# A gated attention layer with a quantised FFN: the FFN's three matrix products made from seven half-block products each

## The diff under test

A product of a matrix in 2 x 2 blocks takes eight half-block products; the change takes seven (Strassen's scheme), of sums and differences of the blocks.

- GpSimd loads the cast weights and makes seven combinations of the four blocks of each of the three matrices, 512 columns each, and stores them to HBM.
- DVE makes seven combinations of x for each pair of token blocks in `x_combine`, split into high and low f16 parts.
- Gate and up run as 24 groups in a tile (gate and up in turn) of seven products, each of four chunks by two matmuls of 256 columns. ACT and DVE add the seven products into four blocks in SBUF (`put_c`, `blocks`). PE goes on with group g once the blocks of group g - 2 are finished.
- `hidden` and `low_h` on DVE, three sums on GpSimd and casts on ACT make seven combinations of h in high and low parts.
- Down runs as seven products of 512 columns, added up into `y_sb` by ACT and DVE.
- `wo` no longer stays in SBUF; it is loaded in each tile through the same ring of five buffers as the FFN's weights. The second buffers of the head pair lie over the FFN's blocks, so the second pair of the next tile is loaded after the tile's last product.

```diff
+    sc_wgu = nc.dram_tensor("sc_wgu", [NJ, 2, 7, 128, 512], F16).ap()
+    sc_wd = nc.dram_tensor("sc_wd", [7, NJ, 128, 512], F16).ap()
...
+        c4 = over([(f"c4_{i}", [128, 4, 256], F32) for i in range(4)])
+        (y_sb,) = over([("y_sb", [128, 4, 2, 512], F32)])
+        kp1, vp1 = tb("kp1", [128, NKT, 2, 128], F16), tb("vp1", [128, NKT, 128])
...
+    GU = ((2, 0, 0, 0, 0, 5), (4, 0, 1, 0, 1, 2), (5, 0, 2, 3, 0, 6), (3, 0, 3, 1, 0, 1),
+          (1, 1, 0, 2, 0, 0), (7, 1, 1, 0, 0, 4), (6, 1, 2, 1, 1, 3))
+    DN = ((2, 0, 1), (4, 2, 6), (3, 4, 5), (7, 0, 3), (6, 2, 2), (5, 6, 0), (1, 4, 4))
+    GRP = ((2, 0), (2, 1), (1, 0), (1, 1), (0, 0), (3, 0), (0, 1), (3, 1))
...
+        if c == 1 and m >= 1:
+            e.wait_ge(sg_mul, 8 * m)
...
+        for n in range(3 * NJ):
+            w, j = n // NJ, n % NJ
+            e.wait_ge(k_full, 2 * (1 + n * 5 // 6))
+            if n >= 1:
+                e.wait_ge(wc_done, n)
+            e.dma_start(out=wa[:], in_=(wg_h, wu_h, wd_h)[w][j].rearrange("k p e -> p k e")).then_inc(wa_in, 16)
+            e.wait_ge(wa_in, 16 * (n + 1))
+            if n >= 1:
+                e.wait_ge(st_w, 16 * n)
+            b0, b1, b2, b3 = (wa[:, 0, 0:512], wa[:, 0, 512:1024], wa[:, 1, 0:512], wa[:, 1, 512:1024])
+            if w < 2:
+                e.tensor_tensor(out=wc[:, 0, :], in0=b2, in1=b3, op=ALU.add)
+                e.tensor_copy(out=wc[:, 1, :], in_=b3)
+                e.tensor_tensor(out=wc[:, 2, :], in0=b0, in1=b1, op=ALU.add)
+                e.tensor_copy(out=wc[:, 3, :], in_=b0)
+                e.tensor_tensor(out=wc[:, 4, :], in0=b0, in1=b3, op=ALU.add)
+                e.tensor_tensor(out=wc[:, 5, :], in0=b1, in1=b3, op=ALU.subtract)
+                e.tensor_tensor(out=wc[:, 6, :], in0=b2, in1=b0, op=ALU.subtract).then_inc(wc_done, 1)
...
+        def x_combine(i):
+            b11, b21 = xnT[0][:, 0:4, :], xnT[0][:, 4:8, :]
+            b12, b22 = xnT[1][:, 0:4, :], xnT[1][:, 4:8, :]
             if i >= 2:
+                e.wait_ge(st_x, 32 * (i // 2))
+            g = [gp[:, 0:512], gp[:, 512:1024]]
+            g4 = [x.rearrange("p (c t) -> p c t", t=128) for x in g]
+            for k, (s0, s1) in ((0, ((b11, b22, ALU.add), (b12, b22, ALU.subtract))),
+                                (2, ((b21, b11, ALU.subtract), (b11, b12, ALU.add))),
+                                (4, ((b21, b22, ALU.add), None))):
+                n = 1 if s1 is None else 2
+                settle()
+                for h, t in enumerate((s0, s1)[:n]):
+                    step(e.tensor_tensor(out=g4[h], in0=t[0], in1=t[1], op=t[2]))
+                settle()
+                step(e.tensor_copy(out=xs_h[:, k:k + n, :], in_=gp[:, 0:512 * n].rearrange("p (k e) -> p k e", k=n)))
+                settle()
+                step(e.tensor_sub(out=xs_l[:, k:k + n, :], in0=gp[:, 0:512 * n].rearrange("p (k e) -> p k e", k=n),
+                                  in1=xs_h[:, k:k + n, :]))
...
+        def slot_load(r):
+            p, k = r % NR, r % NSLOT
+            if r >= NR:
+                slot_free(r - NR)
+            if k < 2 * NGU:
+                g = k // 2
+                n0, n1 = (0, 4) if k % 2 == 0 else (4, 7)
+                e.dma_start(out=wr[p][:, 0:n1 - n0, :], in_=sc_wgu[g // 2, g % 2, n0:n1].rearrange("k p e -> p k e")
+                            ).then_inc(w_in[p], 16)
...
+            for k in range(NR):
+                slot_load(NSLOT * m + k)
             if m + 1 < NT:
                 pair_load(e, NCH * (m + 1))
+            for k in range(NR, NSLOT):
+                slot_load(NSLOT * m + k)
+            if m + 1 < NT:
                 pair_load(e, NCH * (m + 1) + 1)
...
+                h = c4[2 + j % 2]
+                e.wait_ge(h_done, n + 1)
+                if n >= 1:
+                    e.wait_ge(hh_done, n)
+                    e.wait_ge(h_split, n)
+                e.tensor_tensor(out=s5[:, 2, :], in0=h[:, 1, :], in1=h[:, 0, :], op=ALU.subtract)
+                e.tensor_tensor(out=s5[:, 3, :], in0=h[:, 2, :], in1=h[:, 3, :], op=ALU.subtract)
+                e.tensor_tensor(out=s5[:, 4, :], in0=h[:, 0, :], in1=h[:, 3, :], op=ALU.add).then_inc(s3_done, 1)
...
-                for i in range(NCH):
-                    e.matmul(PS(gb), wg_sb[p][:, i, :], xh[:, :, i, :], start=(i == 0), stop=False)
-                    mm = e.matmul(PS(gb), wg_sb[p][:, i, :], xl[:, :, i, :], start=False, stop=(i == NCH - 1))
-                mm.then_inc(ga_full, 1)
...
+            for g in range(NGU):
+                n = NGU * m + g
+                if g == 0:
+                    e.wait_ge(p_done, u1)
+                elif g == 1:
+                    e.wait_ge(f_evac, NCH * (m + 1))
+                else:
+                    e.wait_ge(c_step, 8 * (n - 1))
+                for k, (t, part, i, bank, half, xi) in enumerate(GU):
+                    r = NSLOT * m + 2 * g + part
+                    if i == 0:
+                        e.wait_ge(w_in[r % NR], 16 * (r // NR + 1))
+                    if k == 5:
+                        e.wait_ge(c_step, 8 * n + 1)
+                    elif k == 6:
+                        e.wait_ge(c_step, 8 * n + 3)
+                    o0 = 512 * (4 * (g % 2) + bank) + 256 * half
+                    for c in range(4):
+                        cs = slice(128 * c, 128 * c + 128)
+                        e.matmul(ps[:, o0:o0 + 256], wr[r % NR][:, i, cs], xh[:, :, xi, cs],
+                                 start=(c == 0), stop=False)
+                        mm = e.matmul(ps[:, o0:o0 + 256], wr[r % NR][:, i, cs], xl[:, :, xi, cs],
+                                      start=False, stop=(c == 3))
+                    mm.then_inc(m_done, 1)
...
+            for k, (t, bank, hi) in enumerate(DN):
+                for s in range(2):
+                    if k == 0:
+                        e.wait_ge(wo_evac, 8 * m + 4)
+                    elif k == 2:
+                        e.wait_ge(wo_evac, 8 * m + 8)
+                    elif k == 3:
+                        e.wait_ge(ya_step, 8 * m + 2 + 2 * s)
+                    elif k == 4:
+                        e.wait_ge(yd_step, 16 * m + 1 + s)
+                    elif k == 6:
+                        e.wait_ge(yd_step, 16 * m + 3 + s)
+                    for q in range(3):
+                        r = NSLOT * m + 2 * NGU + 8 + 3 * k + q
+                        if s == 0:
+                            e.wait_ge(w_in[r % NR], 16 * (r // NR + 1))
+                        for i in range(4):
+                            j = 4 * q + i
+                            e.matmul(PS(bank + s), hh[:, j, hi, 128 * s:128 * s + 128], wr[r % NR][:, i, :],
+                                     start=(j == 0), stop=False)
+                            mm = e.matmul(PS(bank + s), hl[:, j, hi, 128 * s:128 * s + 128], wr[r % NR][:, i, :],
+                                          start=False, stop=(j == NJ - 1))
+                        if q == 2:
+                            mm.then_inc(dn_full, 1)
+                        elif s == 1:
+                            mm.then_inc(dn_used, 1)
...
+        def blocks(m, g):
+            n = NGU * m + g
+            c = c4[2 * (g % 2) + (g // 2) % 2]
+            o0 = 512 * 4 * (g % 2)
+            m7, m4 = ps[:, o0:o0 + 256], ps[:, o0 + 256:o0 + 512]
+            m3, m6 = ps[:, o0 + 512:o0 + 768], ps[:, o0 + 768:o0 + 1024]
+            m1, m5 = ps[:, o0 + 1024:o0 + 1280], ps[:, o0 + 1536:o0 + 1792]
+            def add(blk, x, op=ALU.add):
+                e.tensor_tensor(out=c[:, blk, :], in0=c[:, blk, :], in1=x, op=op).then_inc(c_step, 1)
+            e.wait_ge(ca_step, 4 * n + 3)
+            add(2, m4)
+            e.wait_ge(m_done, 7 * n + 3)
+            add(0, m5, ALU.subtract)
+            e.wait_ge(ca_step, 4 * n + 4)
+            add(3, m3)
+            add(1, m5)
+            e.wait_ge(m_done, 7 * n + 5)
+            e.wait_ge(c_step, 8 * n + 3)
+            add(0, m1)
+            add(3, m1)
+            e.wait_ge(m_done, 7 * n + 6)
+            e.wait_ge(c_step, 8 * n + 6)
+            add(0, m7)
+            e.wait_ge(m_done, 7 * n + 7)
+            add(3, m6)
+        def hidden(m, j):
+            n = NJ * m + j
+            gt, h = c4[j % 2], c4[2 + j % 2]
+            e.wait_ge(silu_done, n + 1)
+            e.wait_ge(c_step, 8 * (NGU * m + 2 * j + 2))
+            e.scalar_tensor_tensor(out=h[:], in0=h[:], scalar=S127 * HSCALE, in1=gt[:],
+                                   op0=ALU.mult, op1=ALU.mult).then_inc(h_done, 1)
+            e.wait_ge(h_done, n + 1)
+            if n >= 1:
+                e.wait_ge(hh_done, n)
+                e.wait_ge(h_split, n)
+            e.tensor_add(out=s5[:, 0:2, :], in0=h[:, 0:2, :], in1=h[:, 2:4, :]).then_inc(s2_done, 1)
+        def low_h(m, j):
+            n = NJ * m + j
+            h = c4[2 + j % 2]
+            e.wait_ge(hh_done, n + 1)
+            e.wait_ge(s2_done, n + 1)
```

(220 more changed lines are left out.)

367 lines of the change are left out of this document (137 added, 230 removed).

## The computation

```python
def reference(x, w_q, w_k, w_v, g_q, g_k, w_o, b_o, gamma, beta, w_gate, w_up, w_down):
    xn = layernorm(x)
    # attention: 16 heads of 64
    x_norm = layernorm(xn) * gamma + beta
    q, k = l2_normalize(heads(x_norm @ w_q)), l2_normalize(heads(x_norm @ w_k))
    v = heads(xn @ w_v)
    resonance = 0.5 + 0.5 * tanh((q @ k.T - 0.27) * 15)
    gate_q = 0.25 + 0.75 * sigmoid(q . g_q)
    gate_k = 0.25 + 0.75 * sigmoid(k . g_k)
    s = merge((resonance * gate_q[:, None] * gate_k[None, :]) @ v) @ w_o + b_o
    # FFN: int32 weights of -127 to 127, scaled by 1/127; 1024 -> 3072 -> 1024
    h = silu(xn @ (w_gate / 127).T) * (xn @ (w_up / 127).T)
    return x + s * silu(h @ (w_down / 127).T)
```

## The kernel as it stood

| | |
|---|---|
| measured, 3 runs | 5784.34 us median (5783.8 to 5784.77) |
| profiled execution | 5763.32 us; span of the slowest core 5761.7 us |
| spans of the cores | 5727.4 to 5761.7 us, granted clock 0.993 to 0.999 |
| PE busy | 5711.8 us (99%), 22312 matmuls |
| PE weight loads busy | 2420.4 us (42%) |
| DVE busy | 1378.1 us (24%) |
| ACT busy | 1762.4 us (31%) |
| POOL (GpSimd) busy | 86.9 us (2%) |
| DMA | 510.42 MB, mean 89 GB/s |

### One profiled run, no edit

How to read it: one execution, slowest core, us unless ns; L and a number is a source line. 1 busy time by engine, 2 the same in 40 slices (tenths; PEclk the granted TensorE clock), 3 DMA queues, 4 the chain that set the end, 5 groups by cost and what they waited for, 6 DMA issues and landing times.

```text
span 5761.7 us, 61401 instructions; the slowest of 8 cores (5727.4 to 5761.7 us)
## 1 busy us (share of the span) xinstructions
PE 5711.8 (99%) x22312; PEld 2420.4 (42%) x22312; DVE 1378.1 (24%) x2128; ACT 1762.4 (31%) x2099; POOL 86.9 (2%) x168
## 2 busy tenths in 40 slices
PE   7999999999999999999999999999999999999999
PEld 3444444444334433443443344334434443443344
DVE  5665556555002101200110021002101200210021
ACT  2333333333550063025203500540153035104500
POOL 0000000000000000000000000000000000000000
PEclk9999999999899999999999999999999999999999
DMA  9811111111642144233314432342234134214321
GB/s 196 131 59 66 55 59 60 65 55 48 170 115 84 50 110 114 63 96 102 100 49 110 112 90 62 107 114 70 77 102 111 49 111 114 86 52 111 81 79 55
DMA packets 479234, 510.42 MB, mean 89 GB/s; under 512 B 22944, under 2 KB 351264, under 8 KB 478368
## 3 DMA queue, kind: packets, MB, share of 16 engines
q1 hardware_dynamic: 467552, 454.06, 27.4%
q0 software_dynamic: 11392, 52.44, 4.8%
HBM read 441.13 MB, written 103.02 MB: 94 GB/s over the span
## 4 chain that ended last, share of the span: by engine, by line
PE 99%; DMA 0%; ACT 0%; another core or an unknown queue 0%; issue 0%; DVE 0%; SPq 0%; POOL 0%; ACTq 0%; DVEq 0%; POOLq 0%
PE ps L322 23%; PE ps L746 16%; PE ps L733 8%; PE ps L734 8%; PE ps L805 8%; PE ps L784 6%; PE ps L815 6%; PE ps L813 6%; PE ps L792 6%; PE ps L791 6%; PE ps L785 6%; PE ps L331 1%; PE ps L310 0%; DMA wk_sb<-wk 0%; PE ps L748 0%
## 5 line engine op out<-in xcount | busy, mean ns | idle before, releaser
L897 ACT ACTIVATE p<-ps,cn_sb 128x1024 f32<-128x1024 f32 x1024 | 1087.1, 1114 | 732.6 <-PE ps L748 367.2
L746 PE MATMUL ps<-p,vp 128*64 128x512 f32 x2048 | 946.5, 606 | 0.0
L748 PE MATMUL ps<-p,vp 128*64 128x512 f32 x2048 | 946.5, 606 | 0.0
L733 PE MATMUL ps<-q,kp 128*128 128x512 f16 x2048 | 787.2, 384 | 6.4 <-ACT p L897 6.4
L734 PE MATMUL ps<-q,kp 128*128 128x512 f16 x2048 | 785.0, 383 | 0.0
L784 PE MATMUL ps<-xh,wg 128*128 128x512 f16 x1536 | 582.2, 379 | 0.0
L785 PE MATMUL ps<-xl,wg 128*128 128x512 f16 x1536 | 582.1, 379 | 0.0
L791 PE MATMUL ps<-xh,wu 128*128 128x512 f16 x1536 | 582.1, 379 | 0.0
L792 PE MATMUL ps<-xl,wu 128*128 128x512 f16 x1536 | 582.1, 379 | 0.0
L813 PE MATMUL ps<-wd,hh 128*128 128x512 f16 x1536 | 582.1, 379 | 0.0
L815 PE MATMUL ps<-wd,hl 128*128 128x512 f16 x1536 | 582.1, 379 | 0.0
(11 more groups left out here) (88 smaller groups left out, 3990.4 us busy)
## 6 DMA issues: line engine op xcount, KB each, us to landing
kp<-sc_k SPq DMA_DIRECT2D x64, 1024.0 KB, 8.1
vp<-sc_v SPq DMA_DIRECT2D x64, 1024.0 KB, 8.1
wg<-sc_wg SPq DMA_DIRECT2D x192, 256.0 KB, 2.6
wu<-sc_wu SPq DMA_DIRECT2D x192, 256.0 KB, 3.0
wd<-sc_wd SPq DMA_DIRECT2D x192, 256.0 KB, 2.7
xb<-x SPq DMA_DIRECT2D x32, 512.0 KB, 4.2
sc_v<-vst SPq DMA_DIRECT2D x32, 512.0 KB, 2.9
sc_k<-kst SPq DMA_DIRECT2D x32, 512.0 KB, 2.6
```

The lines of the kernel that those rows point to most:

```text
L733: e.matmul(PS(al + o), kp[p][:, kt, o, :], q1[p][:, :, o, :], start=True, stop=False)
L746: e.matmul(ps[0:64, 512 * acc:512 * acc + 512], vp[p][:, kt, 0:64], p_sb[(u % NW) % NP][:, 0:512], start=(kt == 0), stop=(kt == NKT - 1))
L748: e.matmul(ps[64:128, 512 * acc:512 * acc + 512], vp[p][:, kt, 64:128], p_sb[(u % NW) % NP][:, 512:1024], start=(kt == 0), stop=(kt == NKT ...
L897: e.activation(out=p_sb[w % NP][:], in_=ps[:, 512 * al:512 * al + 1024], func=AF.Sigmoid, scale=SIG_SCALE, bias=sigb).then_inc(p_done, 1)
```

## Forecast, written ahead of the run

The prediction took TensorE to bound the kernel everywhere (chain 99% PE) and summed 5784 - 225 + 30 + 15 to about 5605 us. It gave the gain as 205 to 250 us, no range for the total, and about 5820 us if PE follows DVE.

## Measured

Change in run time: -3.4%.

| | before | changed |
|---|---|---|
| measured | 5784.07 us median | 5584.36 and 5585.24 us |
| ratio, 95% interval | | 0.9662 [0.963, 0.9694] |
| span of the profiled execution | 5761.7 us | 5583.5 us |
| matmuls | 22312 | 26536 |
| PE busy | 99% | 98% |

Of the changed kernel's four times two are left out, 5838.4 and 6577.1 us: in those the cores of one die show a lower granted clock than the others. 5605 us had been forecast.

A forecast was written before the change was run, and what follows sets the result against it.

The forecast's parts named there:

- The gain of gate, up and down: FFN matmuls on TensorE: an eighth fewer columns saves 83 us in down, and 205 to 250 us with gate and up.
- 30 us of stalls: Gate and up, eight tiles: DVE is nearly full, one late link stops PE; 30 us allowed.
- 15 us for tile ends and tail: Tile ends: about 1.5 us of additions before the next Sigmoid, with the tail 15 us.
- Combining x and weights fits beside the projections, if GpSimd doesn't slow DVE: Projections: combining x and weights fits beside them, if GpSimd doesn't slow DVE; no size given.
- The strongest way to the other side: Gate and up: DVE needs 15 us or more a pair, PE follows, 260 us return, about 5820 us; no chance given.

## Looking back

### Why the prediction was right

The forecast was 5605 us, the result 5585 us, with the gain where it was put. The main cause of the outcome is that TensorE, which bounds the kernel, got an eighth less to do in the FFN: gate and up fell from 165.4 to 147.0 us in a tile, down from 82.6 to 72.3 us, 230 us in eight tiles. With one of the seven products computed twice, so that TensorE had eight again, a tile went from 506.0 to 537.4 us, which brings back 251 us; a tile of the kernel before took 533.6 us. The gain is thus that of the product that is saved. The 3.8 us between the two are what the rest of the change costs in a tile: with eight products of half the width gate and up took 168.0 us against 165.4, and the wait at the change of tiles grew by 1.2 us.

- **The gain of gate, up and down (205 to 250 us, 225 in the sum): right.** It measured 230 us. Gate and up were to cost 109 to 113 ns a matmul of 256 columns, and 147.0 us / 1344 is 109.4 ns, so a weight load for each 256 columns hides behind the matmuls (98 ns a load) just as behind 512. The Trainium skill (TensorE: Matmul & The Clock Gate, section "Back-to-back issue gap") gives for one matmul by itself a spacing of N / 2.4 + 2.5 ns, 109.2 ns for 256 columns and 215.8 for 512, and the 109.4 and 215 ns of this case agree with that. For a stream of weight loads and matmuls it gives about 131 ns at 512 columns, which this case does not show.
- **30 us of stalls because DVE is nearly full in gate and up: wrong, they were nearly nil.** The list of TensorE's waits has none for DVE or ACT there; one product in a tile started 0.24 us late, 2 us in all. DVE's durations came out as estimated, 16 x 417 ns and four larger operations of 1.22, 0.70, 1.49 and 0.68 us, 10.8 us a pair of groups against 12.25 us on TensorE; as neighbouring operations overlap, DVE was busy for 112.6 of 147.0 us (77%). The step that failed is from "nearly full" to "stops PE, as only one bank group lies between them": the last addition of a group ended at least 5.1 us before TensorE came back to its banks. The closer waits lay inside a group, for banks that it uses twice, and were met 0.15 to 0.9 us early. With 1.67 us of DVE work added to each pair a tile took 507.5 instead of 506.0 us, 12 us in all.
- **15 us for tile ends and tail: right.** Waits of TensorE for the first Sigmoid of a tile grew by 8.3 us, and the end after the last matmul is 4.8 us longer: about 13 us.
- **"Combining x and weights fits beside the projections, if GpSimd doesn't slow DVE": the condition did not hold, and no price had been put on it.** GpSimd slowed DVE, one row scaling from 1.22 to 1.84 us on average, and the projections waited 37.5 us; the first stage became 39 us longer between the two traces, 41 to 47 us where no stretch of lower clock lay in it. Without GpSimd's sums these waits were gone and the kernel took 5511 to 5513 us, where the changed kernel's cores at the same granted clock took 5552 to 5561 us; with the sums merely started after DVE's combination of x they were 1.2 us, the kernel took 5514 us, and the first stage was as long as in the kernel before, within some 4 us. So it was the meeting of the two and not the length of the combination.
- **The total was closer than its parts, and that was luck.** The terms forecast were -225, +30 and +15 us, -180 in sum; those of the two traces are -230, 0, +13 and, for the first stage, which had been put at nothing, +39 us, -178 in sum. The stalls that did not come and the first stage that was not priced nearly cancelled.
- **The strongest way to the other side (TensorE follows DVE, 5820 us, a sum without the 15 us of tile ends and tail): out**, as TensorE's extra product came at its full price of 251 us and DVE's extra additions at almost none.

### What to carry to other kernels

Where TensorE is busy 99% and the other engines are at a quarter to a third, an eighth fewer columns was nearly an eighth less time: 12.5% in down, and 11.1% in gate and up, whose matmuls became half as wide. There one matmul (109 ns) outlasted its weight load (98 ns), but the runs don't show that it has to: the f32 transposes of the first stage start 109 ns apart, though the rows of their weight loads last 141 ns. Work moved to GpSimd isn't free for DVE: look which DVE instructions read two operands from SBUF or cast, and put GpSimd's elementwise work beside a stretch in which DVE has slack; a change of one wait was worth 44 us here. An engine whose durations sum to 88% of the time need not stop the one that it serves: look for the wait with the smallest margin, which here lay inside a group and not between the two sets of banks. And a condition in a forecast ("if ... doesn't slow ...") needs a price of its own.

### What had not been expected of the hardware

GpSimd and DVE stretch each other, in both directions: a DVE scaling of 1024 elements went from 1.22 to 2.2 us, and GpSimd's sum of 512 from 1.14 to 1.6 and 2.1 us. DVE operations of 16 elements were held up too: of 128 in two such groups, 0.175 us as a median, 46 took over 0.3 us and the longest 1.2 us. In the kernel before none took over 0.18 us; with GpSimd's sums left out but for one block 11 still took over 0.3 us, so the sums are not the whole cause; the rest stays open.
